# Dense matmuls on a zeroed tile at three more places of an attention and decoder kernel

## The edit

One dense matmul is put behind each query mask of group 1 (six) and behind each of the key masks of group 0 that have an index under 6 (four). Six go ahead of the first norm step of unit 0. In the last unit 4, 4, 3, 9, 5, 4 and 4 go ahead of the second half of the output projection, the centring, the variance, the first gates, the last gate, the last values and the down projection, and six ahead of the output turns. They write banks that nothing else holds then.

```diff
-WARM_START, WARM_TURNED, WARM_FIRST = 16, 4, 2
+WARM_START, WARM_TURNED, WARM_FIRST, WARM_SECOND = 16, 4, 2, 1
+WARM_NORMS = 6
+WARM_LAST = {("wo", 1): 4, ("ln",): 4, ("var",): 3, ("g01",): 9, ("g2v0",): 5, ("v12",): 4, ("down",): 4}
+WARM_OUT = 6
@@ mask_by_query(g, i)
-                if g == 0:
-                    keep_warm(WARM_FIRST, O_BANK)
+                if g < 2:
+                    keep_warm((WARM_FIRST, WARM_SECOND)[g], O_BANK)
@@ mask_by_key(g, i)
                 mm.then_inc(a_s2, 1)
+                if g == 0 and i < 6:
+                    keep_warm(WARM_SECOND, O_BANK)
@@ the loop over the steps of TensorE
             for what, *index in in_order(tensor_steps):
+                if (what, *index) == ("norm", 0, 0):
+                    keep_warm(WARM_NORMS, C_BANKS[:, 1, :])
+                if index[0] == UNITS - 1:
+                    keep_warm(WARM_LAST.get((what, *index[1:]), 0), QK_BANKS[:, 1, :])
                 does[what](*index)
 
+            keep_warm(WARM_OUT, QK_BANKS[:, 1, :])
             for c in range(QUERY_CHUNKS):
```

## What the kernel has to compute

```python
def layer0(x, W_kqv, m):            # x: (4, 512, 128) f32, 16 heads of 8
    k, q, v = split(layernorm(x) @ W_kqv, 3)
    score = q @ k.T / sqrt(128) + m * (key - query)
    attn = softmax(where(causal, score, -inf))
    return x + attn @ v

def decoder(x):                     # 6 layers, 16 heads of 64, window 32
    for i in range(6):
        q, k, v = split(shift_tokens(x) @ Wqkv[i], 3)
        q, k = rotary(l2norm(q) * qs[i]), rotary(l2norm(k) * ks[i])
        x = local_attention(q, k, v, window=32) @ Wo[i] + x
        xn = layernorm(shift_tokens(x)) * g[i] + b[i]
        a, gate = split(xn @ W1[i] + b1[i], 2)          # 2 x 341
        x = (a * gelu(gate)) @ W2[i] + b2[i] + x
    return x

def reference(x, ...):
    x = layer0(x, ...)
    return x + decoder(layernorm(x))
```

## Where the time went without the edit

| | before |
|---|---|
| device time, median of 3 | 492.38 us (491.9 to 494.25) |
| profiled execution, its own time | 491.66 us |
| span of its slowest core (core 2) | 489.9 us |
| spans of the other seven cores | 482.4 to 485.8 us |
| PE busy on core 2, whole span | 467.3 us (95%) |
| PE busy on core 2, 110 to 450 us | 338.61 of 340 us, granted clock 1.00 |
| granted clock on core 2, 34 to 54 us | 0.50 |
| granted clock on core 0, 34 to 38 us and 38 to 42 us | 0.50 and 0.78 |
| granted clock on core 2, 88 to 92 us | 0.57 |
| granted clock on core 2, 478 to 490 us | 0.50 |
| granted clock on core 0, 470 to 482 us | 0.50 |

### Profiler output for the unedited kernel

The page is one execution under the profiler, slowest core; times in us unless marked ns, Lnnn a source line. Parts: engine busy times, 40 slices in busy tenths (PEclk is TensorE's granted clock), DMA queues, the critical chain, the costliest instruction groups (busy, mean ns, idle before and its releaser), DMA issues.

```text
span 489.9 us, 12537 instructions; the slowest of 8 cores (482.4 to 489.9 us)
## 1 busy us (share of the span) xinstructions
PE 467.3 (95%) x4950; PEld 324.9 (66%) x4950; DVE 333.2 (68%) x767; ACT 274.9 (56%) x509; POOL 153.5 (31%) x114
## 2 busy tenths in 40 slices
PE   8999997899999999999999999999999999999875
PEld 3444444477686786876868868677688686786653
DVE  3664636667687786867767868678778686786522
ACT  3343453536846657467476674675746846657440
POOL 4020003516326145072341551714416325143000
PEclk9975799899999999999999999999999999999995
DMA  8474000002000402002220004200040001000000
GB/s 217 35 171 133 0 2 1 0 3 71 18 2 2 119 13 87 3 3 62 70 87 3 2 1 130 87 1 3 3 130 1 1 3 43 3 1 2 1 1 16
DMA packets 22596, 18.75 MB, mean 38 GB/s; under 512 B 10506, under 2 KB 19848, under 8 KB 21772
## 3 DMA queue, kind: packets, MB, share of 16 engines
q1 hardware_dynamic: 22540, 17.97, 13.4%
HBM read 17.77 MB, written 0.20 MB: 37 GB/s over the span
## 4 chain that ended last, share of the span: by engine, by line
PE 91%; DVE 4%; ACT 2%; issue 1%; DMA 1%; POOL 0%; SPq 0%; DVEq 0%
PE ring L806 13%; PE ring L887 10%; PE ring L816 9%; PE bank L898 7%; PE bank L922 6%; PE ring L911 6%; PE ring L834 5%; PE bank L940 5%; PE ring L876 4%; PE bank L826 4%; PE bank L962 3%; PE bank L754 2%; PE ring L860 2%; PE ring L843 2%; PE ring L734 2%; PE ring L684 1%
## 5 line engine op out<-in xcount | busy, mean ns | idle before, releaser
L616 POOL TENSOR_TENSOR arena<-arena 128x720 f32<-128x720 f32 x48 | 88.1, 1845 | 67.3 <-DVE arena L1231 65.4
L609 POOL TENSOR_TENSOR arena<-arena,tab_sb 128x720 f32<-128x720 f32 x24 | 41.2, 1715 | 165.4 <-ACT arena L1040 165.4
L806 PE MATMUL ring<-x_sh,w_qk 128*128 128x180 f32 x384 | 74.6, 331 | 2.6 <-DVE arena L1222 2.5
L1067 ACT ACTIVATE arena<-ring 122x720 f32<-122x720 f32 x48 | 37.0, 771 | 69.5 <-PE ring L887 69.4
L1247 DVE SCALAR_TENSOR_TENSOR arena<-ring,arena 128x360 f32<-128x360 f32 x96 | 49.0, 529 | 30.9 <-PE ring L834 30.9
L806 PEld LDWEIGHTS ring<-x_sh,w_qk 128*128 128x128 f32 x384 | 58.2, 189 | 13.9 <-DVE arena L1222 11.0
L1215 DVE STREAM_SHUFFLE arena<-ring 128x360 f32<-128x360 f32 x96 | 54.1, 563 | 0.1
L887 PE MATMUL ring<-arena 64*122 64x90 f32 x768 | 52.3, 276 | 0.0
L816 PE MATMUL ring<-wv_sb,x_sh 128*122 128x512 f32 x96 | 50.0, 624 | 0.3 <-DVE arena L1222 0.3
L1222 DVE TENSOR_TENSOR arena<-ring,tab_sb 128x360 f32<-128x360 f32 x96 | 49.5, 516 | 0.0
L887 PEld LDWEIGHTS ring<-arena 64*122 64x122 f32 x768 | 44.7, 182 | 6.1 <-issue 4.7
(11 more groups left out here) (112 smaller groups left out, 712.6 us busy)
## 6 DMA issues: line engine op xcount, KB each, us to landing
w_qk<-in_L_ffn_Wqk SPq DMA_DIRECT2D x6, 1024.0 KB, 5.0
wv_sb<-in_L_ffn_Wv SPq DMA_DIRECT2D x6, 512.0 KB, 4.2
wo_sb<-in_L_ffn_Wo SPq DMA_DIRECT2D x6, 512.0 KB, 5.1
w_sb<-in_L_ffn_W SPq DMA_DIRECT2D x6, 341.0 KB, 3.2
w_sb<-in_L_ffn_W SPq DMA_DIRECT2D x6, 128.0 KB
tab_raw<-rotary SPq DMA_DIRECT2D x1, 720.0 KB, 10.9
mask_sb<-masks SPq DMA_DIRECT2D x1, 264.0 KB, 5.3
x_tok<-in_x SPq DMA_DIRECT2D x1, 256.0 KB, 3.4
```

The lines of the kernel that those rows point to most:

```text
L616: pool.tensor_tensor(dst, dst, swapped[i % 2].rearrange("p k (a t) -> p k a t", a=STEP_PAIRS), ALU.add).then_inc(s_rot, 1)
L806: mm = pe.matmul(QK_BANKS[:, k, j * UNIT:(j + 1) * UNIT], w_qk[l % 2][:, k, pair * P:(pair + 1) * P], x_sh[l % 2][:, x_window(u)], start=T ...
```

## On the chip

Change in run time: -1.1%.

The kernel with the change takes 487.59 us in the median of five runs, against 492.38 us. Four of them took 485.93 to 487.68 us; one took 520.61 us, with all four cores of one die at a mean granted clock of only 0.902 to 0.912, and executions of that kind are left out of every ratio here. The ratio is 0.989, 95% interval 0.9863 to 0.9917: faster by 1.1%, about 5.4 us. Measured again on another occasion, the same kernel gave 0.9887 (0.985 to 0.9923).

The account below looks back on a forecast made before the run. TensorE was taken to bound the kernel, busy 95% of the span. From 492.4 us, 5 us (slowest core), 1 us and 0.5 us were taken off for about 486 us, 481 to 492 in 8 of 10 cases.

Parts of the forecast that it names:

- 5 us early: Global attention, slowest core: about 6 us net from holding the clock, entered as 5 us, allowing for stays that remain.
- 1 us in the last unit: Last unit: full clock worth 2.7 us on core 2, dense matmuls cost about 2.2 us elsewhere included; net gain 1 us.
- 0.5 us ahead of the norms: Six dense matmuls near 1.9 us of idle time: cost little, may save 1 us of value projections; 0.5 us entered.
- The slowest core is the one with the long stay at 0.50 early on: Global attention: slowest core 5.7 us behind the other die's median, its first 1.2 GHz stay 24 us against 7 to 11.
- The allowance for stays that remain: Global attention: one dense matmul behind each later mask holds the clock only in most executions, so 5 us is entered.
- The ten cost 2.3 us: Global attention: ten added dense matmuls lie on TensorE's path, 0.23 us each at full clock, 2.3 us in all.
- The other side: Clock falls anyway at all three places: about 4.5 us added early, 5 us at the end, about 499 us; slower 0.11.
- the stretch from 110 to 450 us unchanged: Between 110 and 450 us TensorE is already at full clock, so nothing changes there.

## Review

### Why the prediction was right

The forecast was 486 us with a range of 481 to 492; 487.59 us was measured, 5.4 us less than before by the ratio. The main cause of the gain is the forecast one: ten dense matmuls between 28 and 36 us keep TensorE at 2.4 GHz through the global attention on most cores. With those ten alone the kernel took 488.1 us, ratio 0.9921, 3.9 us of the gain; and of 32 cores traced with them 5 fell to 1.2 GHz there, of 24 without them all. The sum (5 us early, 1 us in the last unit, 0.5 us ahead of the norms) was 1.1 us too large, nearly all of it in the first term. Point by point:

- **The slowest core is the one with the long stay at 0.50 early on: right.** Before, it started the decoder at 78.34 us and the others at 71.7 to 74.1 us. With the change the last one started it at 73.70 us, 4.64 us sooner. On the seven others the gain is small, since the dense matmuls cost nearly what their shorter stay cost: 72.32 to 70.92 us on core 0.
- **5 us early for the slowest core: a little too much.** 3.9 us was measured with the early ones alone. The allowance for stays that remain was needed: two of eight cores in that run, and one of eight with the whole change, still fell to 0.50 for several microseconds between 30 and 42 us.
- **The ten cost 2.3 us: about right.** One costs 0.22 us in the timeline, and 0.43 us of their sum went into a wait on VectorE that shrank from 0.75 to 0.32 us, so about 1.8 us (2.2 - 0.4), an estimate.
- **The six ahead of the norms cost little and save up to 1 us: true on the core, not in the time.** Core 0 took 390.20 us instead of 391.07 us for the decoder up to the last output projection. But taking the six out of the whole change moved it only from 486.26 to 486.6 us, with ratios 0.9887 and 0.9901 whose intervals overlap. The forecast had nothing on the other side of this term: with the six a stay at 0.50 turned up ahead of the last output projection on some cores, up to 392.6 us for the same stretch, and the slowest core of the profiled execution was one of them.
- **The last unit nets 1 us: right, with both terms of it too large.** The dense matmuls there were put at 2.2 us on the path and cost 1.5: 0.87 us in the middle of the output projection, 0.11 us ahead of the last gate and 0.56 us ahead of the output turns. The others went into waits: from the centring to the first gates it is 3.33 us with and without them. The full clock to the end was put at 2.7 us on the slowest core and at 3.5 us where the clock falls earlier; from the first gates to the last residual, with the dense matmuls in it, it gave 2.29 us on the slowest core (9.52 to 7.23) and 2.98 us on core 0 (10.21, from 470.22 to 480.43, to 7.23). The two errors offset each other, which is luck. With the last unit's part alone the kernel took 491.77 us, ratio 0.9972, 1.4 us less by the ratio and 0.9 us between the medians.
- **The other side, where the clock falls in spite of the dense matmuls, didn't happen, but it is real.** With the added matmuls contracting over one row instead of 128, the clock fell to 0.50 between 30.4 and 32.9 us on every core and the kernel took 504.66 us, ratio 1.0252. The forecast price of that case, 499 us, doesn't follow from its own terms: 4.5 us early and 5 us at the end on top of 492.4 us are 501.9 us. That is still too low for the one-row kernel, whose added matmuls run at half clock in the path of the last steps (20.7 to 23.7 us, against 14.9). And of the three places the clock fell at two: ahead of the norms only two of eight cores fell.

The Trainium skill ("TensorE: Matmul & The Clock Gate", Part 1: The HAM clock gate) says that the clock is gated by how busy the engine has been and is at one of two ratios, 4/8 or 8/8. The traces show these two, 0.50 and 1.00, and for 3.5 us on two cores a third, 0.81 (below). On how busy, the profile's busy share must not be taken for it: the one-row kernel was 100% busy at 0.50 from 34 to 54 us, and the kernel before likewise.

### What to carry to other kernels

Where TensorE is always busy and the granted clock is 0.50 all the same, look at what it is busy with. Here the clock stood at 0.50 through 20 us of matmuls mostly over 32 rows or into 32 columns, and ten 128x512 bf16 matmuls over 128 rows among them, within 8 us and at 0.22 us each, were worth more than they cost; over one row they weren't. Put such matmuls where the engine waits anyway and check each for the path: four in an unbroken run of real matmuls were paid in full (0.87 us), and six ahead of the output turns cost 0.56 us. A stay removed at one place may return at another, so read the granted clock over the whole span afterwards. When the time is that of the slowest of several cores, judge the change by the worst core, since a stay at low clock that hits one or two cores in eight sets the time.

### What had not been expected

- **The same work, stays of very different length.** The stay at 0.50 in the global attention lasts 7 to 11 us on seven cores and 24 us on one in the kernel before, with the same work; with only the six ahead of the norms two cores had one of 20.5 us. A core caught by the long one starts the decoder some 6 us later. It sets the time: of 27 executions of the kernel before, run beside the experiments, 24 had one to four cores over 488 us and took 490.95 to 493.03 us, one took 529.53 us, and the two that had no core over 488 us took 487.67 and 487.94 us. Why it lasts longer on some cores was not found.
- **A stay moved.** With the stay at 80 to 92 us gone, some cores fall to 0.50 between 456 and 471 us instead, 370 us later (9 of 24 cores with dense matmuls ahead of the norms; 0 of 32 without). On eight of the nine the clock is at 1.00 all the way between. One such stay of 7 us costs 2.4 us (392.57 us against 390.16 for the decoder), more than the 1.0 us that the missing earlier one saves. What ties the two together wasn't settled.
- **A one-row matmul is not a cheap filler.** Four in a row take 1.03 us, the same as over 128 rows. The Trainium skill ("TensorE: Matmul & The Clock Gate", Why this matters for your kernels) says of 32 rows that one matmul takes as long as with 128; the trace agrees, here for one row. In alternation with 128-row masks it even costs more, 0.53 us from mask to mask against 0.34 us.
- **A third clock level, for 3.5 us on two cores.** The Trainium skill (same page, Part 1: The HAM clock gate) tells all-core kernels with dense matmuls on random data to budget 1.95 GHz, 13/16 of the full clock, for a whole die while the load lasts. Here cores 4 and 5 of the kernel after were granted 0.81 between 115.3 and 119.0 us, while cores 6 and 7 of their die were at 1.00. That level is there, but neither on the whole die nor for the whole load: in the kernel before all eight cores were granted 1.00 from 110 to 450 us, with PE busy for 338.6 of 340 us. For this mix of matmuls the measurement decides. It cost core 5 about 0.5 us (390.64 us for the decoder against 390.15). The forecast had the stretch from 110 to 450 us unchanged; whether these 3.5 us have to do with the change isn't known.
